# The first up factors in two halves of row tiles, on two DMA queues

## The chip, the cores and the metric

The kernel runs on one core of one Trainium2 chip. The metric is the device time of one execution in microseconds (us). Below, TensorE is PE (its weight loads are PEld), VectorE is DVE, ScalarE is ACT, GpSimd is POOL and SyncE is SP; a letter q behind a name (SPq, ACTq, DVEq) is that engine's sequencer, which issues DMAs and loads registers.

## What is computed

Each of 32 batch rows x[b] (128 tokens x 128 features, fp32) goes through a two-layer block whose weights are corrected by low-rank factors, a common pair and one pair of the expert that the row's number itok[b] names:

```
hidden = x @ wi.T  + 2 * (x @ common_wi_a.T) @ common_wi_b.T + 2 * (x @ experts_wi_a[e].T) @ experts_wi_b[e].T
hidden = relu(hidden)                                    # 128 x 512
out    = hidden @ wo.T + 2 * (hidden @ common_wo_a.T) @ common_wo_b.T + 2 * (... experts_wo_a[e], experts_wo_b[e])
result = x + out
```

B = 32 rows, D = 128, F = 512, rank R = 16 for both pairs, E = 8 experts.

## The kernel before

The kernel first merges the weights and then runs every row through them. The factors of one expert and the common ones make a stack of 32 rows (TILE_ROWS, 16 own and 16 common), so the product of such a stack (32 x 128 by 32 x 512) is that expert's whole correction. Four stacks lie in one 128-row tensor: round 0 holds experts 0 to 3, round 1 experts 4 to 7. In the rows of the profile the stacks of the first layer are `upf_sb` (host tensors up_0 and up_1, 320 KB each), those of the second layer are `down_sb` (down_0) and a part of `next_sb`, which also holds wi and the first two rows.

What happens at the start, engine by engine:

- **SP** issues, in this order and with no wait, up_0, up_1, wi_rows_down (into next_sb), xt_1, wo_t, xt_2, x_0, x_1 (lines 98 to 105). Later it stores the output.
- **ACT** issues ids (the 32 expert numbers, 128 bytes) and down_0 (lines 133 and 134).
- **PE** first runs seven matmuls on constants, 512 columns each (WARM_UP, line 234), which nothing reads. Then it waits for up_0 (upf_in[0]) and makes the four products of round 0, waits for up_1 and makes the four of round 1 (line 243). Each product goes to a PSUM bank of its own: experts 0, 1, 2 to up_ps0 to up_ps2, expert 3 to wi_ps, experts 4 to 7 to low_ps0 to low_ps3. Each product is one instruction of the program and two matmul records of the profile; the four stacks of a round lie on four different row groups of the array and run side by side.
- **ACT** copies the products of experts 0, 2, 4, 6 to SBUF (line 138) and then half of expert 7's (line 141); **DVE** copies those of 1, 3, the other half of 7, and 5 (line 171), after it has loaded the numbers of the first four rows (LOADED_AHEAD, line 167) into registers. The copies count on w1_copied[0] (experts 0 to 3) and w1_copied[1] (4 to 7).
- **PE** makes the products of the second layer's factors in the same banks (line 251): for round 0 it waits for down_0 and for all four copies of w1_copied[0], for round 1 for next_sb and w1_copied[1].
- **DVE** then merges wi and a row's correction into row_w1 (line 178), **POOL** merges wo (line 128).

After that PE runs the up products of the rows (line 267, four matmuls a row), with 17 rows made ahead of the first down product, and the down products (line 277, four a row) alternate with the rest. The order on each engine is written out by hand; nothing is scheduled.

Of the kernel before, what the change touches and what calls it, by code (L numbers as in the profile page):

```python
# [3 lines left out]
B, S, D, F, R, E = 32, 128, 128, 512, 16, 8  # L4
# [3 lines left out]
ROUNDS = E // TILES  # L8
# [2 lines left out]
OUT_BUFS = 4  # L11
OUT_PAIRS = B // 2
X_HALF = B // 2
WARM_UP = (512,) * 7
FIRST = 2
EARLY = 17
SLOT_SEEN = EARLY
LOADED_AHEAD = 4
PE_LOADED_AHEAD, PE_LOADED_FROM = 12, 2
COPY_BEHIND = (1, 3, 5, 7)  # L20
FROM_PSUM = 4
# [2 lines left out]
COPIES_BEFORE_UP = (1, 2, 3)  # L24


def build(nc, xt_1, xt_2, x_0, x_1, ids, up_0, up_1, down_0, wi_rows_down, wo_t, out):
    F32, I32 = mybir.dt.float32, mybir.dt.int32
    ALU, ACT = mybir.AluOpType, mybir.ActivationFunctionType

# [2 lines left out]
    with ctx:  # L33
        def sb(name, shape, dt=F32):
            return ctx.enter_context(nc.sbuf_tensor(name, shape, dt))
# [4 lines left out]
        def sem(name):  # L40
            return ctx.enter_context(nc.semaphore(name))

        ids_sb = sb("ids_sb", [1, B], I32)
        xt_rest = sb("xt_rest", [128, B - FIRST, S])
        x_sb = sb("x_sb", [128, B, D])
        wo_sb = sb("wo_sb", [128, CH, D])


        upf_sb = sb("upf_sb", [128, ROUNDS, D + F])
        down0_sb = sb("down0_sb", [128, F + D])  # L50

        next_sb = sb("next_sb", [128, NEXT])
# [1 line left out]
        xt_first = next_sb[:, F:F + FIRST * S].rearrange("p (j t) -> p j t", j=FIRST)  # L54

        def upf(r):
            return upf_sb[:, r, :]

        def downf(r):
            return next_sb[:, F + FIRST * S:NEXT] if r else down0_sb[:, :]  # L60
# [12 lines left out]
        up_ps = [bank(f"up_ps{k}") for k in range(SLOTS)]  # L73
        wi_ps = bank("wi_ps")

        ids_in, next_in, wo_in, down0_in = sem("ids_in"), sem("next_in"), sem("wo_in"), sem("down0_in")
        upf_in = [sem(f"upf_in{r}") for r in range(ROUNDS)]
        xt_in = [sem(f"xt_in{k}") for k in range(2)]
        x_in = [sem(f"x_in{k}") for k in range(2)]

# [11 lines left out]
        def table_bank(e):  # L92
            return (up_ps + [wi_ps] + low_ps)[e]

        with nc.Block() as block:
            @block.sync
            def _(sp):
                sp.dma_start(upf(0), up_0).then_inc(upf_in[0], 16)
                sp.dma_start(upf(1), up_1).then_inc(upf_in[1], 16)
                sp.dma_start(next_sb[:, :], wi_rows_down).then_inc(next_in, 16)  # L100
                sp.dma_start(xt_rest[:, 0:EARLY - FIRST, :], xt_1).then_inc(xt_in[0], 16)
                sp.dma_start(wo_sb[:, :, :], wo_t).then_inc(wo_in, 16)
                sp.dma_start(xt_rest[:, EARLY - FIRST:, :], xt_2).then_inc(xt_in[1], 16)
# [26 lines left out]

            @block.scalar
            def _(act):
                act.dma_start(ids_sb[:, :], ids).then_inc(ids_in, 16)
                act.dma_start(downf(0), down_0).then_inc(down0_in, 16)

                for e in (0, 2, 4, 6):
                    act.wait_ge(w1_product, e + 1)
                    act.activation(w1[:, e, :], table_bank(e)[:, :], ACT.Copy).then_inc(w1_copied[e // TILES], 1)  # L138

                act.wait_ge(half_copied, 1)  # L140
                act.activation(w1[:, 7, HALF:F], table_bank(7)[:, HALF:F], ACT.Copy)\
                    .then_inc(w1_copied[1], 1)

                def copy_w2(e):
                    act.wait_ge(w2_product[e // TILES], e % TILES + 1)
                    act.activation(w2_raw[:, e, :], table_bank(e)[:, :], ACT.Copy, scale=ALPHA).then_inc(w2_copied, 1)  # L146

                def relu(j):
                    act.wait_ge(up_product, j + 1)
                    act.activation(hidden[:, j, :, :].rearrange("p c t -> p (c t)"), up_ps[j % SLOTS][:, :],  # L150
                                   ACT.Relu).then_inc(hidden_made, 1)

                for e in range(TILES):
                    copy_w2(e)
                for j in range(B):
                    relu(j)
                    if j == 0:

                        act.wait_ge(w2_copied, TILES)
                        act.activation(wi_ps[:, :], wi_sb, ACT.Copy).then_inc(wi_copied, 1)  # L160
                    if j in COPY_BEHIND:
                        copy_w2(TILES + COPY_BEHIND.index(j))

            @block.vector
            def _(dve):
                def load_expert(j):
                    return dve.value_load(ids_sb[0:1, j:j + 1], min_val=0, max_val=E - 1)

                def copy_w1(e, columns, copied):
                    dve.wait_ge(w1_product, e + 1)  # L170
# [2 lines left out]
                def make_row_w1(j):  # L173
# [3 lines left out]
                    for cols in (slice(0, HALF), slice(HALF, F)) if j == 0 else (slice(0, F),):  # L177
# [12 lines left out]
                        merge.then_inc(row_w1_made, 1)  # L190
                    if j + LOADED_AHEAD < B:
                        experts.append(load_expert(j + LOADED_AHEAD))

# [5 lines left out]
                                      low_ps[n % TILES][:, 0:2 * D].rearrange("p (r d) -> p r d", r=2),  # L199
                                      x_sb[:, 2 * n:2 * n + 2, :], ALU.add).then_inc(out_made, 1)  # L200

                dve.wait_ge(ids_in, 16)
                experts = [load_expert(j) for j in range(LOADED_AHEAD)]
                copy_w1(1, F, w1_copied[0])
                copy_w1(3, F, w1_copied[0])
# [22 lines left out]
            def _(pe):  # L228
# [3 lines left out]

                for columns in WARM_UP:
                    pe.matmul(low_ps[3][:, 0:columns], ones(128), ones(columns), start=True, stop=True)  # L234

                def load_expert(j):
                    return pe.value_load(ids_sb[0:1, j:j + 1], min_val=0, max_val=E - 1)

                for r in range(ROUNDS):
                    pe.wait_ge(upf_in[r], 16)  # L240
                    for i in range(TILES):
                        tile = slice(i * TILE_ROWS, (i + 1) * TILE_ROWS)
                        pe.matmul(table_bank(r * TILES + i)[:, :], upf(r)[tile, 0:D], upf(r)[tile, D:D + F],  # L243
                                  start=True, stop=True).then_inc(w1_product, 1)
# [47 lines left out]
                for j in range(EARLY):  # L292
                    if j == FIRST:
                        pe.wait_ge(xt_in[0], 16)
                        pe.wait_ge(ids_in, 16)
                    up(j)
                    if PE_LOADED_FROM <= j < PE_LOADED_FROM + PE_LOADED_AHEAD:
                        experts.append(load_expert(j - PE_LOADED_FROM))
# [64 lines left out]
```

## Time and profile before

| | |
|---|---|
| median of 3 runs | 69.53 us (69.44 to 69.88) |
| the profiled execution | 70.05 us |
| its span on the core | 68.8 us |
| PE matmul busy | 65.4 us, 95% of the span |
| PE weight load busy | 61.1 us, 89% |
| DVE, ACT, POOL busy | 30.1, 26.7, 10.1 us |
| chain that ended last | PE 89%, DMA 5%, DVE 2% |

The span is the stretch from the first to the last instruction; the execution's time holds 1.25 us around it. Matmul records overlap where row groups run side by side, and their ends are modelled. The chain that ended last is followed back from the last instruction to what released each step. A landing is the moment at which a transfer's semaphore has its full count.

### The profile page before, as it was taken

The page shows a single profiled execution, that of the slowest core. Times are in us where ns is not written, and L with a number is a line of the kernel's source. Part 1 is how long each engine was busy: PE and PEld are TensorE (multiplying, and loading weights), DVE is VectorE, ACT ScalarE, POOL GpSimd, SP SyncE. Part 2 cuts the span into 40 slices and gives each one's busy share as a digit, 9 for nine tenths or more (in the row PEclk, how much of TensorE's full clock was granted, in tenths as well). Part 3 has the DMA queues.
Part 4 walks back from the last instruction along what each step waited for, and adds up shares of the span by engine and source line. Part 5 has one row for each costly group of instructions (what it writes and reads, how often), then busy time and mean ns, then how long its engine had stood idle before and what let it go on. Part 6 is the DMA issues. An engine that isn't in the chain of part 4 may idle for free.

```text
span 68.8 us, 1754 instructions
## 1 busy us (share of the span) xinstructions
PE 65.4 (95%) x599; PEld 61.1 (89%) x599; DVE 30.1 (44%) x54; ACT 26.7 (39%) x47; POOL 10.1 (15%) x12
## 2 busy tenths in 40 slices
PE   5998799999999999999999999999999999999980
PEld 2232799999999999999999999999999999999970
DVE  0005986976877572531523514505415325202040
ACT  0706899988866663303303213023033032031100
POOL 1000003999994000000000000000000000000000
PEclk9999999999999999999999999999999999999999
DMA  0999999996000000102112022022021020220222
GB/s 0 246 421 427 429 421 430 429 429 276 14 0 0 0 10 0 53 23 76 35 51 76 0 76 76 10 76 76 1 76 45 31 83 7 72 81 0 76 76 76
DMA packets 3753, 8.23 MB, mean 120 GB/s; under 512 B 418, under 2 KB 2594, under 8 KB 3490
## 3 DMA queue, kind: packets, MB, share of 16 engines
q1 hardware_dynamic: 3600, 7.80, 29.7%
q10 hardware_dynamic: 146, 0.33, 1.2%
q8 instruction: 5, 0.08, 0.5%
q14 instruction: 2, 0.02, 0.1%
HBM read 6.03 MB, written 2.10 MB: 118 GB/s over the span
## 4 chain that ended last, share of the span: by engine, by line
PE 89%; DMA 5%; DVE 2%; issue 0%
PE up_ps L267 42%; PE low_ps L277 40%; DMA upf_sb<-up 5%; PE up_ps L243 3%; DVE w L171 2%; PE up_ps L251 2%; PE low_ps L251 1%; PE up_ps L277 1%; DVE out_sb L224 0%; PE wi_ps L243 0%; PE wi_ps L251 0%
## 5 line engine op out<-in xcount | busy, mean ns | idle before, releaser
L150 ACT ACTIVATE hidden<-up_ps 128x512 f32<-128x512 f32 x32 | 19.1, 598 | 32.4 <-PE up_ps L267 32.2
L277 PE MATMUL low_ps<-w,hidden 128*128 x248 | 30.1, 275 | 0.0
L267 PE MATMUL up_ps<-xt_rest,row_w 128*128 128x128 f32 x240 | 29.3, 275 | 0.0
L277 PEld LDWEIGHTS low_ps<-w,hidden 128*128 128x128 f32 x248 | 28.9, 192 | 0.0
L267 PEld LDWEIGHTS up_ps<-xt_rest,row_w 128*128 128x128 f32 x240 | 28.0, 192 | 0.0
L178 DVE SCALAR_TENSOR_TENSOR row_w<-w,wi_ps 128x512 f32<-128x512 f32 x28 | 19.1, 683 | 3.9 <-PE up_ps L267 1.9
L198 DVE TENSOR_TENSOR out_sb<-low_ps,x_sb 128x256 f32<-128x256 f32 x15 | 6.4, 425 | 25.9 <-PE low_ps L277 25.9
L128 POOL TENSOR_TENSOR w<-w_raw,wo_sb 128x512 f32<-128x512 f32 x8 | 9.9, 1275 | 11.0 <-DVE row_w L178 11.0
L234 PE MATMUL low_ps<-const-bfloat16-1.0 128*128 128x512 bf16 x7 | 3.1, 627 | 0.8 <-PEq L356 0.8
L171 DVE COPY w<-up_ps 128x512 f32<-128x512 f32 x1 | 0.7, 692 | 5.9 <-PE wi_ps L243 5.9
L178 DVE SCALAR_TENSOR_TENSOR row_w<-w,next_sb 128x512 f32<-128x512 f32 (+1 forms) x5 | 2.8, 584 | 0.4
L234 PEld LDWEIGHTS low_ps<-const-bfloat16-1.0 128*128 128x128 bf16 x7 | 0.9, 138 | 2.1 <-issue 2.1
L146 ACT ACTIVATE w_raw<-low_ps 128x512 f32<-128x512 f32 x4 | 2.4, 594 | 0.0
L251 PEld LDWEIGHTS up_ps<-down_sb 32*128 32x128 f32 x24 | 1.0, 186 | 1.4 <-issue 1.4
L138 ACT ACTIVATE w<-up_ps 128x512 f32<-128x512 f32 x2 | 1.1, 594 | 2.9 <-PE wi_ps L243 2.9
L267 PE MATMUL up_ps<-next_sb,row_w 128*128 128x128 f32 x16 | 2.1, 281 | 0.0
L267 PEld LDWEIGHTS up_ps<-next_sb,row_w 128*128 128x128 f32 x16 | 1.9, 191 | 0.1
L138 ACT ACT_TABLE_LOAD x1 | 1.3, 1283 | 1.7 <-PEq L356 1.7
L243 PE MATMUL up_ps<-upf_sb 32*128 32x512 f32 x6 | 1.8, 996 | 0.1
L243 PE MATMUL wi_ps<-upf_sb 32*128 32x512 f32 x2 | 1.8, 993 | 0.0
L251 PE MATMUL up_ps<-down_sb 32*128 32x128 f32 x24 | 1.2, 282 | 0.6 <-DVE w L171 0.6
L146 ACT ACTIVATE w_raw<-up_ps 128x512 f32<-128x512 f32 x3 | 1.6, 598 | 0.3 <-PE wi_ps L251 0.3
(22 smaller groups left out, 14.2 us busy)
## 6 DMA issues: line engine op xcount, KB each, us to landing
x_sb<-x SPq DMA_DIRECT2D x2, 1024.0 KB, 12.9
xt_rest<-xt SPq DMA_DIRECT2D x2, 960.0 KB, 8.3
out<-out_sb SPq DMA_DIRECT2D x15, 128.0 KB, 1.7
next_sb<-wi_rows_down SPq DMA_DIRECT2D x1, 704.0 KB, 5.6
upf_sb<-up SPq DMA_DIRECT2D x2, 320.0 KB, 3.6
down_sb<-down ACTq DMA_DIRECT2D x1, 320.0 KB, 4.2
wo_sb<-wo_t SPq DMA_DIRECT2D x1, 256.0 KB, 7.6
out<-out_sb SPq DMA_DIRECT2D x2, 64.0 KB, 1.5
```

Source lines behind the costliest of these rows:

```text
L128: pool.tensor_tensor(w2[:, e, :, :].rearrange("p c d -> p (c d)"), w2_raw[:, e, :], wo_sb[:, :, :].rearrange("p c d -> p (c d)"), ALU.add) ...
L138: act.activation(w1[:, e, :], table_bank(e)[:, :], ACT.Copy).then_inc(w1_copied[e // TILES], 1)
L146: act.activation(w2_raw[:, e, :], table_bank(e)[:, :], ACT.Copy, scale=ALPHA).then_inc(w2_copied, 1)
L150: act.activation(hidden[:, j, :, :].rearrange("p c t -> p (c t)"), up_ps[j % SLOTS][:, :], ACT.Relu).then_inc(hidden_made, 1)
L171: dve.tensor_copy(w1[:, e, 0:columns], table_bank(e)[:, 0:columns]).then_inc(copied, 1)
L178: merge = dve.scalar_tensor_tensor(out=row_w1[:, j % SLOTS, cols], in0=w1[:, bass.ds(experts[j], 1), cols].rearrange("p e f -> p (e f)"), ...
L198: dve.tensor_tensor(out_sb[:, n % OUT_BUFS, :, :], low_ps[n % TILES][:, 0:2 * D].rearrange("p (r d) -> p r d", r=2), x_sb[:, 2 * n:2 * n + ...
L234: pe.matmul(low_ps[3][:, 0:columns], ones(128), ones(columns), start=True, stop=True)
L243: pe.matmul(table_bank(r * TILES + i)[:, :], upf(r)[tile, 0:D], upf(r)[tile, D:D + F], start=True, stop=True).then_inc(w1_product, 1)
L251: product = pe.matmul(table_bank(r * TILES + i)[:, c * D:(c + 1) * D], downf(r)[tile, c * 128:(c + 1) * 128], downf(r)[tile, F:F + D], sta ...
L267: product = pe.matmul(up_ps[j % SLOTS][:, c * S:(c + 1) * S], row_w1[:, j % SLOTS, c * 128:(c + 1) * 128], xt(j), start=True, stop=True)
L277: product = pe.matmul(into, hidden[:, j, c, :], w2[:, bass.ds(experts[j], 1), c, :].rearrange("p e d -> p (e d)"), start=(c == 0), stop=(c ...
```

## The change

up_0 becomes two tensors. up_0_low has row tiles 0 and 1 (64 partitions, experts 0 and 1) and 32 more columns, whose first row holds the expert numbers as raw bits; up_0_high has row tiles 2 and 3. SP issues the low half where it issued up_0, ACT issues the high half where it issued ids, and the transfer of ids is gone. PE waits for the low half ahead of tile 0 and for the high half ahead of tile 2. DVE waits for the low half ahead of its first register load, and loads 2 numbers ahead, not 4. PE's own wait for ids is gone. The last of the seven constant matmuls has 128 columns, not 512.

```diff
-WARM_UP = (512,) * 7
+WARM_UP = (512,) * 6 + (128,)
-LOADED_AHEAD = 4
+LOADED_AHEAD = 2
...
-        ids_sb = sb("ids_sb", [1, B], I32)
-        upf_sb = sb("upf_sb", [128, ROUNDS, D + F])
+        up0_sb, up1_sb = sb("up0_sb", [128, D + F + B]), sb("up1_sb", [128, D + F])
+        ids_sb = up0_sb[0:1, D + F:].bitcast(I32)
...
-                sp.dma_start(upf(0), up_0).then_inc(upf_in[0], 16)
-                sp.dma_start(upf(1), up_1).then_inc(upf_in[1], 16)
+                sp.dma_start(up0_sb[0:64, :], up_0_low).then_inc(up0_in[0], 16)
+                sp.dma_start(upf(1), up_1).then_inc(up1_in, 16)
...
-                act.dma_start(ids_sb[:, :], ids).then_inc(ids_in, 16)
+                act.dma_start(up0_sb[64:128, 0:D + F], up_0_high).then_inc(up0_in[1], 16)
                 act.dma_start(downf(0), down_0).then_inc(down0_in, 16)
...
-                dve.wait_ge(ids_in, 16)
+                dve.wait_ge(up0_in[0], 16)
...
                 for r in range(ROUNDS):
-                    pe.wait_ge(upf_in[r], 16)
+                    if r == 1:
+                        pe.wait_ge(up1_in, 16)
                     for i in range(TILES):
+                        if r == 0 and i % 2 == 0:
+                            pe.wait_ge(up0_in[i // 2], 16)
...
                     if j == FIRST:
                         pe.wait_ge(xt_in[0], 16)
-                        pe.wait_ge(ids_in, 16)
```

On PE, from its first instruction to the first product of down factors (up_ps<-upf_sb are experts 0 to 2, wi_ps<-upf_sb is expert 3, low_ps<-upf_sb are 4 to 7), the program before has

```order
L234 MATMUL low_ps<-const-bfloat16-1.0 128x512 x7
L243 MATMUL up_ps<-upf_sb 128x512 [waits upf_in0]
L243 MATMUL up_ps<-upf_sb 128x512 x2
L243 MATMUL wi_ps<-upf_sb 128x512
L243 MATMUL low_ps<-upf_sb 128x512 [waits upf_in1]
L243 MATMUL low_ps<-upf_sb 128x512 x3
L251 MATMUL up_ps<-down_sb 128x128 [waits w1_copied0,down0_in]
```

and the changed program has

```order
L235 MATMUL low_ps<-const-bfloat16-1.0 128x512 x6
L235 MATMUL low_ps<-const-bfloat16-1.0 128x128
L248 MATMUL up_ps<-up_sb 128x512 [waits up0_in0]
L248 MATMUL up_ps<-up_sb 128x512
L248 MATMUL up_ps<-up_sb 128x512 [waits up0_in1]
L248 MATMUL wi_ps<-up_sb 128x512
L248 MATMUL low_ps<-up_sb 128x512 [waits up1_in]
L248 MATMUL low_ps<-up_sb 128x512 x3
```

The order of the products is the same; a second wait stands ahead of expert 2's, and the last constant matmul is a quarter as long.

On DVE, the start of the program before (ids_sb is the row of expert numbers, w<-up_ps the copy of expert 1, w<-wi_ps that of expert 3):

```order
L167 TENSOR_LOAD ids_sb [waits ids_in]
L167 ISA x2
L167 TENSOR_LOAD ids_sb
L167 ISA x2
L167 TENSOR_LOAD ids_sb
L167 ISA x2
L167 TENSOR_LOAD ids_sb
L167 ISA x2
L171 COPY w<-up_ps 128x512 [waits w1_product]
L171 COPY w<-wi_ps 128x512 [waits w1_product]
```

and the same place of the changed program:

```order
L168 TENSOR_LOAD up_sb [waits up0_in0]
L168 ISA x2
L168 TENSOR_LOAD up_sb
L168 ISA x2
L172 COPY w<-up_ps 128x512 [waits w1_product]
L172 COPY w<-wi_ps 128x512 [waits w1_product]
```

Two register loads instead of four now stand behind the landing of the low half and ahead of the copy of expert 1.

## Rows read from the trace of the kernel before

**Rows 1.** The page's first line: the span and the number of instructions.
```profile
span 68.8 us, 1754 instructions
```

**Rows 2.** Chain that ended last, in order of time: start us, us, what.
```profile
0.74 3.20 DMA upf_sb<-up
...
5.88 1.28 DVE w L171 x2
...
9.48 16.27 PE up_ps L267 x144
```

**Rows 3.** Busy time by stretch: stretch, length, each engine (instructions), clock, DMA share, GB/s.
```profile
9.40:66.90 57.50, 57.44 (x516) 57.25 (x512) 26.57 (x48) 22.15 (x40) 9.90 (x8) 1.00 0.23 90
```

**Rows 4.** Timeline of the first DMA issues: start us, us, engine, line, out<-in.
```profile
0.73 0.51 ACTq L133 DMA_DIRECT2D ids_sb<-ids  x1
0.74 0.38 SPq L98 DMA_DIRECT2D upf_sb<-up  x1
1.17 0.43 SPq L99 DMA_DIRECT2D upf_sb<-up  x1
1.27 0.37 ACTq L134 DMA_DIRECT2D down_sb<-down  x1
1.65 0.42 SPq L100 DMA_DIRECT2D next_sb<-wi_rows_down  x1
```

**Rows 5.** DVE's register loads by line, up to 14 us: ns min/median/max, first and last start.
```profile
L167 DVEq TENSOR_LOAD <-ids_sb x11: 297/303/554, 1.9 to 13.4; - x11
L167 DVEq FUSED_REGOPS  x11: 183/190/197, 2.5 to 13.7; - x11
```

**Rows 6.** Issue to landing by tile: upf_sb (two transfers), down_sb, next_sb, xt_rest (two).
```profile
DMA to landing us min/median/max: 3.2/3.6/4.1
...
DMA to landing us min/median/max: 4.2/4.2/4.2
...
DMA to landing us min/median/max: 5.6/5.6/5.6
...
DMA to landing us min/median/max: 7.4/8.3/9.2
```

**Rows 7.** Busy time by stretch of the first transfers, columns as in group 3.
```profile
0.75:1.75 1.00, 0.98 (x3) 0.43 (x4) 0.00 (x0) 0.08 (x1) 0.00 (x0) 1.00 0.05 5
1.75:2.75 1.00, 1.00 (x4) 0.30 (x2) 0.00 (x0) 1.00 (x1) 0.00 (x0) 1.00 0.84 172
2.75:3.25 0.50, 0.50 (x2) 0.15 (x1) 0.00 (x0) 0.20 (x1) 0.00 (x0) 1.00 1.00 348
...
4.00:5.00 1.00, 1.00 (x4) 0.50 (x8) 0.00 (x0) 0.00 (x0) 0.00 (x0) 1.00 1.08 429
```

**Rows 8.** Timeline of PE's matmuls from the constant ones to the second down products.
```profile
0.77 3.15 PE L234 MATMUL low_ps<-const-bfloat16-1.0 128*128 128x512 bf16 x7 [0.77 <-PEq L356]
...
3.98 1.23 PE L243 MATMUL up_ps<-upf_sb 32*128 32x512 f32 x3
...
5.00 0.79 PE L243 MATMUL up_ps<-upf_sb 32*128 32x512 f32 x3
...
5.62 1.03 PE L243 MATMUL low_ps<-upf_sb 32*128 32x512 f32 x8
...
8.30 1.17 PE L251 MATMUL low_ps<-next_sb 32*128 32x128 f32 x32
```

**Rows 9.** Timeline of ACT's and DVE's copies of the first products.
```profile
5.82 1.08 ACT L138 ACTIVATE w<-up_ps 128x512 f32<-128x512 f32 x2 [2.86 <-PE wi_ps L243]
5.86 0.69 DVE L171 COPY w<-up_ps 128x512 f32<-128x512 f32 x1 [5.86 <-PE wi_ps L243]
6.47 0.68 DVE L171 COPY w<-wi_ps 128x512 f32<-128x512 f32 x1
6.79 1.09 ACT L138 ACTIVATE w<-low_ps 128x512 f32<-128x512 f32 x2
...
7.74 0.42 ACT L141 ACTIVATE w<-low_ps 128x256 f32<-128x256 f32 x1
```

More of the change, by code:

```diff
@@ L24, with build @@
 COPIES_BEFORE_UP = (1, 2, 3)
-def build(nc, xt_1, xt_2, x_0, x_1, ids, up_0, up_1, down_0, wi_rows_down, wo_t, out):
+def build(nc, xt_1, xt_2, x_0, x_1, up_0_low, up_0_high, up_1, down_0, wi_rows_down, wo_t, out):
     F32, I32 = mybir.dt.float32, mybir.dt.int32
@@ L56, in upf @@
         def upf(r):
-            return upf_sb[:, r, :]
+            return up1_sb[:, :] if r else up0_sb[:, 0:D + F]
         def downf(r):
@@ L74, in build @@
         wi_ps = bank("wi_ps")
-        ids_in, next_in, wo_in, down0_in = sem("ids_in"), sem("next_in"), sem("wo_in"), sem("down0_in")
-        upf_in = [sem(f"upf_in{r}") for r in range(ROUNDS)]
+        next_in, wo_in, down0_in = sem("next_in"), sem("wo_in"), sem("down0_in")
+        up0_in, up1_in = [sem(f"up0_in{h}") for h in range(2)], sem("up1_in")
         xt_in = [sem(f"xt_in{k}") for k in range(2)]
@@ L166, in load_expert @@
                 def load_expert(j):
-                    return dve.value_load(ids_sb[0:1, j:j + 1], min_val=0, max_val=E - 1)
+                    return dve.value_load(ids_sb[:, j:j + 1], min_val=0, max_val=E - 1)
                 def copy_w1(e, columns, copied):
@@ L236, in load_expert @@
                 def load_expert(j):
-                    return pe.value_load(ids_sb[0:1, j:j + 1], min_val=0, max_val=E - 1)
+                    return pe.value_load(ids_sb[:, j:j + 1], min_val=0, max_val=E - 1)
                 for r in range(ROUNDS):
-                    pe.wait_ge(upf_in[r], 16)
+                    if r == 1:
+                        pe.wait_ge(up1_in, 16)
                     for i in range(TILES):
+                        if r == 0 and i % 2 == 0:
+                            pe.wait_ge(up0_in[i // 2], 16)
                         tile = slice(i * TILE_ROWS, (i + 1) * TILE_ROWS)
@@ L342 @@
     wi_and_rows = [np.asarray(L0_cond_wi).T, x[0:FIRST].transpose(2, 0, 1).reshape(128, -1)]
+    number_rows = np.zeros((64, B), np.int32)
+    number_rows[0] = np.asarray(itok_B_0_7)
+    number_rows = number_rows.view(np.float32)
     arrays = {
@@ L348 @@
         "x_1": lay(x[X_HALF:B].transpose(1, 0, 2)),
-        "ids": lay(np.asarray(itok_B_0_7).reshape(1, B)),
-        "up_0": lay(up_factors[0]),
+        "up_0_low": lay(np.concatenate([up_factors[0, 0:64], number_rows], 1)),
+        "up_0_high": lay(up_factors[0, 64:128]),
         "up_1": lay(up_factors[1]),
```

## The prediction

> **What bounds the kernel now.** I read the span first [rows 1], then the chain that ended last in order of time [rows 2], then the stretch behind it by engine [rows 3]. The reader is to see two parts. From 9.40 to 66.90 us PE is busy for 57.44 of 57.50 us [rows 3]: in this part PE waits for nobody, and nothing in the change touches its work. Ahead of it lies a start of 9.4 us in which PE waits. The chain there [rows 2] is: the transfer of up_0, 0.74 to 3.94 us; the products of round 0 (3.98 to 5.79 [rows 8]); two DVE copies, 5.88 to 7.16; then the down-factor products; and from 9.48 the rows' up products. So whatever comes earlier in this start, at the place where the last of its strands meets, comes off the end one for one, and the largest conceivable gain is small.
>
> Which strands meet? PE's down-factor products of round 0 need the copies of experts 0 to 3; those of round 1, which start at 8.30 right behind round 0's [rows 8], need ACT's five copies, which end at 7.74 + 0.42 = 8.16 [rows 9]. Strand A goes through expert 1's product, then DVE's copies of 1 and 3 back to back. Strand B goes through round 1's products (end 5.62 + 1.03 = 6.65 [rows 8]) and ACT's copies of 4, 6 and half of 7, from 6.79 [rows 9]. The two are only about 0.1 us apart (8.16 against 8.30), which will cap the gain.
>
> **The landing of the low half.** up_0 is issued at 0.74 [rows 4] and lands 3.2 us later at 3.94 [rows 2, 6]. By the DMA rates [rows 7], 5 KB move up to 1.75 us, 172 KB up to 2.75 and 348 x 0.5 = 174 KB up to 3.25. That is 351 KB by 3.25, so the 328,000 bytes of up_0 are through at about 3.2, and the landing comes 0.75 us behind. The low half is 64 x 672 x 4 bytes = 172 KB. If its packets all went ahead of the high half's, they would be through at about 2.75 and land at 2.75 + 0.75 = 3.5: 0.45 earlier. If the packets of the two queues take turns from the first one on, the low half is through when everything is, and lands at 3.94 or some hundredths later: gain nothing. The nearest row of two transfers on the two queues is up_1 on SP's (issued 1.17, lands 4.1 later at 5.27) beside down_0 on ACT's (1.27 + 4.2 = 5.47) [rows 4, 6]: they end 0.2 apart, so they took turns. That speaks for the late end. Against it speaks the slow stretch: from 1.75 to 2.75 the rate is 172 GB/s where 429 is reached later [rows 7], so there the bandwidth isn't what limits one transfer, and a second one beside it needn't take half. If in that stretch each half gets what up_0 got alone, the low half is through by 2.75 too. I take 0.2 us of the 0.45, a little on the late side of the middle, so a landing at about 3.75.
>
> The Trainium skill (DMA: Bandwidth & Descriptors, Rules for kernel authors) says of two transfers to disjoint partition halves "Don't bother — they serialize", since both spread over the same 16 engines. The pair up_1 and down_0 agrees with it, the slow stretch at 172 GB/s is what it doesn't speak of. By the rule alone the landing doesn't move and the sum is 69.53; by my reading of the rows it moves by 0.2.
>
> **The high half and what stands behind it on ACT's queue.** It takes the place of ids at 0.73. ids' issue took 0.51 us as the first on ACT [rows 4], up_0's on SP 0.38; the high half falls between, and down_0 stays at about 1.2 to 1.3. High lands between 3.7 and 4.1. It carries experts 2 and 3. DVE copies 3 only behind 1, 0.61 us later (5.86 to 6.47 [rows 9]), ACT copies 2 behind 0. So a high half up to about 0.5 us behind the low one costs nothing on strand A. down_0 landed at 5.47 and is needed at 7.16, cover 1.7 us.
>
> **The products of round 0.** Their columns run slowly at first. The first four passes take 3.98 to 5.00 us and the second four to 5.79, together 1.81; round 1's eight equal ones take 1.03 in all [rows 8]. The page prints a granted clock of 1.00 for all stretches, but the constant matmuls give 7 x 512 columns in 3.15 us, 1.1 to 1.2 columns per ns: that is the level of 1.2 GHz, and round 1 runs at 2.4. So the clock rises during round 0. If it rises at the same moment as now, products that start 0.2 us earlier run 0.2 us more at the low level and end only about 0.1 us earlier; if the rise moves along, the whole 0.2. I take 0.15 for strand A: copies of 1 from 5.71, of 3 until 7.0, the down products behind it.
>
> **Strand B.** Round 1 needs up_1. It now lands at 5.27; its products begin at 5.62, when the array is free of round 0 [rows 8]. In the change the number of bytes ahead of it is the same, but ACT's queue has more to give from the start, so up_1 shares more with down_0 and lands between 5.27 and 5.47 (when both are through today). Weight load and first column take 0.3 us, which gives 5.6 to 5.8 by this bound; freed by round 0 the array could start at 5.5. Taken: 5.55, ending 0.07 earlier. ACT begins expert 4's copy 0.14 us behind the end of round 1 (6.65 to 6.79), being occupied with copy 2; this slack of about 0.08, beside a usual 0.06 from a product's end to its copy (5.79 to 5.86 [rows 8, 9]), lets ACT come 0.07 + 0.08 = 0.15 earlier. That fits strand A. With the 0.1 between 8.16 and 8.30 the cap is about 0.25 us, whatever the low half does.
>
> **What costs nothing.** DVE's register loads take 303 ns each (the first 554) and 190 ns of register work behind each [rows 5]. Before, four started at 1.9, when ids had landed; now two start at 3.75 and are through 0.55 + 0.19 + 0.30 + 0.19 = 1.23 us later, near 5.0; the copy they stand ahead of starts at 5.7. Cover about 0.7 us; if the low half landed at 4.3 it would still hold. Four loads behind the same landing would take 2 x 0.49 more, to 5.96, and hold up strand A by 0.25: so LOADED_AHEAD = 2 pays for moving the numbers. In the loop one number is still loaded per row, ahead of its use, behind a PE-bound stage. PE's wait for ids is dropped at a point when ids had been there for 9 us. The shorter last constant matmul: 384 of 3,584 columns, 384 / 3,584 x 3.15 = 0.34 us, so PE is free at 3.6, not 3.92. Without it a landing at 3.75 would be lost to the queue ahead. next_sb lands at 1.65 + 5.6 = 7.25 [rows 4, 6] and is needed at 8.2, xt_1 lands 7.4 us after an issue at about 2.1, 9.5, and is needed at about 11: bytes ahead of them are the same (4 KB more), both stay covered.
>
> **Sum.** Profiled execution: span 68.8 - 0.15 = 68.65, time 70.05 - 0.15 = 69.90. That execution is 0.52 above the median of the runs, so on the median: 69.53 - 0.15, about 69.4.
>
> **The rivals.**
> 1. *The halves take turns on the DMA engines and nothing lands earlier.* For it: up_1 and down_0, 0.2 apart. Against: the slow stretch. PE then waits from 3.6 to 3.98. Time 69.5. Chance 0.25.
> 2. *Strand B takes over.* up_1 lands 0.3 later than now, at 5.57 (both queues through together, and a bit more): round 1 ends at 6.9, ACT's copies shift by 0.15 to 0.2, minus the 0.1 of slack. Time 69.6, up to 69.9. Decides from an up_1 landing of about 5.45. Chance 0.1.
> 3. *The clock rises later.* The constant matmuls end 0.34 us earlier; if the low half isn't earlier too, PE stands idle for 0.4 us instead of 0.06 just ahead of the rise, with half of its row groups idle for a while when only the low half is there. Should the chip then hold the low level past round 0, round 1 takes 1.8 us instead of 1.03, and the 2.1 us of down-factor products up to 9.4 near twice as long: +1 to +2.8 us, time 70.5 to 72.3, say 71.5. It decides from a rise later than about 5.8 us. For it: the rise falls within round 0, so there is little to spare. Against: the idle time is small against the 3.15 us of work ahead of it. The Trainium skill (TensorE: Matmul & The Clock Gate, The HAM clock gate) says that sustained activity releases the throttle; the rows agree in that the first 3.15 us of work run at the low level, and no row shows what an idle 0.4 us would do. Chance 0.05.
> 4. *More than the cap*: low lands at 3.5, up_1 no later, the rise of the clock moves along: 0.3 to 0.45 us. Time 69.15. Chance 0.1. A gain above 0.7 us would need the clock to rise earlier by itself: 0.04 more.
>
> The main forecast, 69.25 to 69.47, has 0.45; 0.01 is left for what I haven't thought of.
>
> **How the numbers follow.** 1% of 69.53 is 0.7 us, about what a measurement of this kernel can tell from no change. Faster by more takes the last case of rival 4: 0.04. Slower by more takes the clock, 0.05, and what I haven't thought of: 0.06. The rest, 0.90, is within 1%. The range holds the main forecast and rivals 1, 2 and most of 4: from 69.1 (the full 0.45) to 69.85 (rival 2's end), which also takes in that the runs before lie from 69.44 to 69.88.
>
> **What would show it.** In the changed kernel's profile: the low half's issue to landing about 3.0 us (3.75), the high half's 3.1 to 3.3; the constant matmuls end at 3.6 and the first product starts at 3.8; DVE's first copy at about 5.7 and ACT's expert 4 copy at 6.65; the last ACT copy ends at about 8.0; the stage of up products starts at 9.33, not 9.48, and takes as long as before. The loads on DVE end before 5.2. Wrong would be: a low landing at 3.9 or later (rival 1), ACT idle ahead of the copy of expert 4 with up_1 as the releaser of round 1 (rival 2), or passes of round 1 that last 1 us each (rival 3).

## The result and the profile after

| | before | changed |
|---|---|---|
| median | 69.75 us (69.44 to 70.20, 6 runs) | 70.92 us (70.41 to 73.95, 6 runs) |
| ratio, 95% interval | | 1.0142 [1.0098, 1.0185] |
| profiled execution, span | 70.05, 68.8 us | 70.91, 69.6 us |
| up stage begins (x144 in the chain) | 9.48 us | 10.33 us |

The changed kernel is slower by 1.4%. The forecast was 69.4 us with a range to 69.85. In two later comparisons the same program came out at 1.0231 [1.0176, 1.0287] and at 0.9993 [0.9926, 1.0059]; the second figure rests on the four lowest of twelve executions. The ratios leave out executions that lie more than about 1.5% above the fastest of the same kernel, and the changed kernel's own executions are spread more widely than that, so where it matters all of them are listed.

The page of the changed kernel, its first line:

```profile
span 69.6 us, 1753 instructions
```

The chain that ended last, in order of time (start us, us, what); it answers to [rows 2]:

```profile
0.74 0.58 ACTq L134
...
1.35 6.87 DMA down_sb<-down
...
8.27 0.39 PE up_ps L256 x3
...
9.44 0.89 PE low_ps L256 x32
```

The chain no longer goes through the first factors at all. It goes through ACT's sequencer, which is busy issuing the high half, and then through down_0, which ACT issues second and which is on its way for 6.87 us (4.2 before, [rows 6]). It lands at 8.22. The first DMA issues, which answer to [rows 4]:

```profile
0.74 0.54 SPq L99 DMA_DIRECT2D up_sb<-up_low  x1
0.74 0.58 ACTq L134 DMA_DIRECT2D up_sb<-up_high  x1
1.34 0.56 SPq L100 DMA_DIRECT2D up_sb<-up  x1
1.35 0.83 ACTq L135 DMA_DIRECT2D down_sb<-down  x1
1.95 0.42 SPq L101 DMA_DIRECT2D next_sb<-wi_rows_down  x1
```

An issue of 64 partitions takes 0.54 to 0.58 us where one of 128 took 0.38, and the next one on each queue takes 0.56 and 0.83. PE and the copies, which answer to [rows 8, 9]:

```profile
0.77 2.83 PE L235 MATMUL low_ps<-const-bfloat16-1.0 128*128 128x512 bf16 x7 [0.77 <-PEq L364]
3.63 1.39 PE L248 MATMUL up_ps<-up_sb 32*128 32x512 f32 x5
...
5.01 1.30 PE L248 MATMUL low_ps<-up_sb 32*128 32x512 f32 x8
5.13 0.69 DVE L172 COPY w<-up_ps 128x512 f32<-128x512 f32 x1 [5.13 <-PE up_ps L248]
5.74 0.68 DVE L172 COPY w<-wi_ps 128x512 f32<-128x512 f32 x1
...
7.14 0.39 ACT L142 ACTIVATE w<-low_ps 128x256 f32<-128x256 f32 x1
...
8.27 0.39 PE L256 MATMUL up_ps<-down_sb 32*128 32x128 f32 x3 [1.96 <-DMA down_sb<-down]
```

The two strands came earlier, by more than forecast: DVE's copies end at 6.42 instead of 7.16, ACT's last at 7.53 instead of 8.16. Then PE stands idle until 8.27 for down_0. (The products were fast from the first one on in this execution, 587 to 692 ns a pass, which will matter.) The tile views of up_sb, down_sb and next_sb give issue to landing (min/median/max), as in [rows 6]:

```profile
DMA to landing us min/median/max: 2.8/3.5/3.6
...
DMA to landing us min/median/max: 6.9/6.9/6.9
...
DMA to landing us min/median/max: 6.5/6.5/6.5
```

The low half lands at 3.58, the high half at 4.28, up_1 near 4.97, next_sb at 1.95 + 6.5 = 8.4. Behind 10.33 the up and down stages take as long as before. (One of the six executions took 73.95 us; it has no trace, and its mean granted clock on record is 0.977 where the others have 1.000. A trace below shows what such a figure goes with.)

### The profile page after: what moved, and what is told of

The parts are those of the page before. It is cut to its first block, busy times and chain, and to the rows that moved or that the text cites. A ratio compares the mean times of both kernels' runs of the same rounds, so it can differ in the third digit from the quotient of the medians.

```text
span 69.6 us, 1753 instructions
## 1 busy us (share of the span) xinstructions
PE 64.9 (93%) x599; PEld 61.1 (88%) x599; DVE 30.2 (43%) x54; ACT 26.9 (39%) x47; POOL 10.1 (15%) x12
## 4 chain that ended last, share of the span: by engine, by line
PE 85%; DMA 10%; ACTq 1%; DVE 0%; issue 0%
PE up_ps L272 41%; PE low_ps L282 40%; DMA down_sb<-down 10%; PE up_ps L256 2%; PE up_ps L282 1%; PE low_ps L256 1%; ACTq L134 1%; DVE out_sb L225 0%; PE wi_ps L256 0%
## 5 line engine op out<-in xcount | busy, mean ns | idle before, releaser
L235 PE MATMUL low_ps<-const-bfloat16-1.0 128*128 128x512 bf16 (+1 forms) x7 | 2.8, 581 | 0.8 <-PEq L364 0.8
L248 PE MATMUL up_ps<-up_sb 32*128 32x512 f32 x6 | 1.8, 640 | 0.0
L248 PEld LDWEIGHTS up_ps<-up_sb 32*128 32x128 f32 x6 | 0.6, 182 | 1.0 <-DMA up_sb<-up_low 0.6
```

## The experiments

Theory Q: the late down_0, second on ACT's queue, is the cost. Theory C, later called W: it is the moment at which TensorE's clock rises. W+ adds to W what the split does: PE idle for longer ahead of the low half, and then half of its row groups in use. Each run's "up stage" is the start of the x144 piece in its own chain, and "round 1" the median time of a pass of experts 4 to 7 (a pass is one matmul record of 512 columns): near 588 ns when the clock is at the high level, 1,056 when it is at the low one. A ratio compares with the kernel before in the same comparison.

### First group: is it down_0?

The kernel before, unchanged.

> The kernel before, unchanged, with a second profile. What is asked: do the landings (up_0 3.94, down_0 5.47, next_sb 7.25 us) and the pace of round 0's products (998 ns a pass) repeat? Theory Q (the change's cost lies in the late landing of down_0 on ACT's queue) expects down_0 to land below 6 us again and a time of 69.4 to 69.9. Theory C (what differs between the two programs is when the clock rises in the profiled execution) allows round 0's passes to come out at 590 to 690 ns here too, with a time still near 69.7.

Measured: 70.06 us, 0.9997 [0.9933, 1.0061]. Up stage 9.62, up_0 lands at 4.12, round 1 588 ns.

The changed kernel with down_0 moved to SP:

```diff
                 sp.dma_start(upf(1), up_1).then_inc(up1_in, 16)
+                sp.dma_start(downf(0), down_0).then_inc(down0_in, 16)
...
-                act.dma_start(downf(0), down_0).then_inc(down0_in, 16)
```

> The changed kernel, but down_0 is issued by SP, between up_1 and wi_rows_down; ACT issues only the high half. Theory Q: every engine then takes down_0 ahead of next_sb's larger packets; it lands at about 5.5 to 6 us, PE's down products start at about 6.5 to 6.9 and the time is 68.8 to 69.4, below the kernel before. Next to bind is next_sb (7.3 to 8.4). Theory R (the cost is the queue of SP: issues slowed from 0.38 to 0.54 us, all landings late on some DMA engines whoever issues down_0): down_0 still lands beyond 7 us, the time stays at 70.5 to 71.

Measured: 71.48 us, 1.0174 [1.0084, 1.0264]. Both theories miss. down_0 lands in time (1.95 + 4.6 = 6.6) and the time is worse. Its tile view of up_sb:

```profile
L248 PE MATMUL low_ps<-up_sb x8: 1056/1056/1056, 5.9 to 7.3; 32*128 32x512 f32 x8
```

All of round 1 ran at the low level; before, it took 588 ns a pass [rows 8]. The up stage begins at 11.02.

The changed kernel with up_0 whole, the numbers in it, on SP:

```diff
-                sp.dma_start(up0_sb[0:64, :], up_0_low).then_inc(up0_in[0], 16)
+                sp.dma_start(up0_sb[:, :], up_0).then_inc(up0_in[0], 16)
...
-                act.dma_start(up0_sb[64:128, 0:D + F], up_0_high).then_inc(up0_in[1], 16)
```

> The changed kernel with up_0 in one transfer of 128 partitions on SP, the expert numbers in its extra columns; ACT issues only down_0, as its first. The short constant matmul and the two register loads ahead stay. Theory Q: ACT's queue is free for down_0, which lands at 5.0 to 5.6; up_0 lands near 3.9; time 69.4 to 69.8, as before. Theory N (the numbers in the first transfer, the loads behind it or the shorter constant matmul cost the time): 70.3 or more.

Measured: 70.44 us (70.32, 70.39, 70.48, 71.79), 1.0046 [0.9972, 1.0119]. By the expectation's bounds that is theory N's, but the kernel before beside it had 70.15, and the difference isn't clear of noise. down_0 lands at 4.9, but up_0 only at 4.7, with down_0 beside it from the start; up stage 9.81.

The same with a spare transfer ahead of down_0:

```diff
+                act.dma_start(spare_sb[64:128, :], up_1[64:128, :]).then_inc(spare_in, 16)
                 act.dma_start(downf(0), down_0).then_inc(down0_in, 16)
```

> The same as the run with up_0 whole, with one more transfer that nothing needs: ACT first loads 64 partitions x 640 of up_1 into a spare buffer (164 KB), then down_0. Theory Q: a transfer of half an up tensor ahead of down_0 on ACT's queue, with equal transfers on SP's at the same time, is enough to make down_0 land at 7 to 8.3 us; time 70.3 to 71. The bytes alone (164 KB at 429 GB/s, 0.38 us) would give a landing of about 5.9, and no loss, since down_0 is wanted at 7.1.

Measured: 70.97 us (70.31, 70.39, 71.55, 72.25); the ratio, 1.0039 [0.9943, 1.0135], rests on the lower two. The profile is of the slowest. down_0's landing moves from 4.9 to 7.0 (1.32 + 5.7), so a transfer ahead of it does make it late. But PE was still at round 1, at 1,136 ns a pass, until 8.98, and didn't wait for down_0: up stage 11.68. Four executions spread over 1.9 us: something else varies.

### Second group: the constant work

The kernel before with the short last constant matmul:

```diff
-WARM_UP = (512,) * 7
+WARM_UP = (512,) * 6 + (128,)
```

> The kernel before with one edit: the last constant matmul has 128 columns instead of 512. Theory W (the shorter constant work makes the clock rise later in a share of the executions, as in the run with down_0 on SP, where passes of 1,056 ns went on until 7.3 us): the median rises by 0.3 to 1.3 us and the spread widens. Theory Q (the change's cost is down_0 on ACT's queue): nothing moves, within 0.2 us of before.

Measured: 70.15 us beside 70.13, 1.0037 [0.9998, 1.0077]. By itself the edit costs at most a few tenths; up_0 landed at 3.80, PE was idle for 0.2 us.

The changed kernel with the long one (`WARM_UP = (512,) * 7`):

> The changed kernel with the constant matmuls of before (seven of 512 columns). Theory W: it comes back to within 0.4 us of the kernel before, although down_0 lands late. Theory Q: down_0 still lands at 7 to 8.3 us, PE's down products start at its landing and the time stays 70.6 to 71.2.

Measured: 70.62 us, 1.0067 [1.0021, 1.0113]; thirteen executions, eleven from 69.81 to 70.95, two at 73.11 and 73.78. The profiled one is the slowest, with down_0 landing at 1.35 + 8.3 = 9.7. Its stretches (columns as in [rows 3], the clock is the third figure from the end):

```profile
8.00:9.00 1.00, 0.00 (x0) 0.00 (x0) 0.36 (x1) 0.40 (x2) 0.00 (x0) 1.00 1.03 424
9.00:10.00 1.00, 0.27 (x4) 0.28 (x8) 0.00 (x0) 0.00 (x0) 0.00 (x0) 0.65 0.96 379
10.00:11.00 1.00, 1.00 (x24) 1.00 (x28) 0.85 (x3) 0.00 (x0) 0.00 (x0) 0.50 1.14 466
```

PE had nothing to do from 7.3 us on, the granted clock fell to 0.50, and the down products ran at the low level: up stage 13.19. So a late down_0 costs in two ways, the wait itself and, when it is long, the clock. Over this whole execution the mean granted clock is 0.976. The same figure stands on record for the 73.11 us execution here and 0.977 for the 73.95 us one of the first comparison, so a fall of the clock is their likely cause too; no execution of the kernel before has it. The time came out 0.49 above the kernel before (70.13), just beyond the 0.4 of theory W and at the low edge of theory Q's range.

Both halves on SP, down_0 alone on ACT:

```diff
                 sp.dma_start(up0_sb[0:64, :], up_0_low).then_inc(up0_in[0], 16)
+                sp.dma_start(up0_sb[64:128, 0:D + F], up_0_high).then_inc(up0_in[1], 16)
...
-                act.dma_start(up0_sb[64:128, 0:D + F], up_0_high).then_inc(up0_in[1], 16)
```

> The changed kernel with both halves issued by SP, low and then high; ACT issues only down_0, first. Theory Q: down_0 lands at 4.9 to 5.6 us as in the run with up_0 whole. The low half then has ACT's down_0 beside it and lands at 3.7 to 4.0. Time 69.7 to 70.2 if the clock rises by 5.5, that is 0.6 or more below the changed kernel. Theory W: no better than the changed kernel's 70.9, since PE's idle time ahead of round 0 is as long.

Measured: 72.20 us (71.01 to 72.78); the ratio, 1.0227 [1.0113, 1.0342], rests on the two lowest of six. The low half lands at 4.5, the high one at 5.4, up_1 at 6.7, though down_0 is there at 3.8. Round 1 1,054 ns, up stage 11.56. As theory W expected, and worse.

down_0 on SP and the long constant work together:

> Both suspects taken away: down_0 issued by SP behind up_1, and the long constant work. If Q and W are both at work this is the one that comes to or below the kernel before: 69.2 to 69.9, with down_0 landing below 6.6 us and passes of round 0 that turn fast by 5.5 us. If neither suspect is the cause (the two issues side by side, or the smaller packets of the halves, slow every landing), it stays above 70.5.

Measured: 70.69 us, 1.0132 [1.0063, 1.0201]. That is the last case of the expectation, above 70.5, so on the median these two edits don't remove the cost. The profile is of the fastest execution (70.28) and close to before's (round 1 588 ns, up stage 9.70, down_0 at 6.1); no trace shows what the others did. The low half landed at 3.89, no earlier than up_0 whole, the high half at 4.6: the split itself brings nothing here either.

### Third group: the wait for down_0 taken away

The changed kernel, unchanged:

> The changed kernel, unchanged, beside the three below and with a second profile. Theory Q (down_0, behind the high half on ACT's queue, lands late and PE's down products start at its landing): down_0 lands at 6.9 to 9.7 us again, after the last copy of experts 0 to 3, and the time is 70.5 to 71.2. Rival L (the low half's landing is what sets the end, as before): PE's down products follow DVE's copy of expert 3 by 0.1 us.

Measured: 71.58 us, 1.0231 [1.0176, 1.0287], all six from 71.20 to 71.64. down_0 landed at 1.34 + 4.6 = 6.0 this time, and nobody waited for it; the expectation of theory Q failed. Its chain:

```profile
0.74 3.15 DMA up_sb<-up_low
...
3.94 1.71 PE up_ps L248 x3
...
6.50 1.57 PE low_ps L248 x7
8.07 0.35 PE up_ps L256 x4
...
9.56 1.06 PE low_ps L256 x32
```

and its tile view of up_sb:

```profile
L248 PE MATMUL low_ps<-up_sb x8: 1056/1056/1056, 5.8 to 7.2; 32*128 32x512 f32 x8
```

and ACT's copies of experts 4 and 6 in its timeline:

```profile
7.75 1.08 ACT L139 ACTIVATE w<-low_ps 128x512 f32<-128x512 f32 x2 [0.62 <-PE low_ps L248]
```

Both rounds ran at the low level. PE went from round 1 straight into the down products (8.07), the first of them at the low level too, so the chain stays on PE. ACT waited 0.62 us for round 1 and began its copies at 7.75 instead of 6.79 [rows 9], but that isn't on the chain here. Up stage 10.62.

Without the wait:

```diff
-                pe.wait_ge(down0_in, 16)
...
-                                                downf(r)[tile, c * 128:(c + 1) * 128], downf(r)[tile, F:F + D],
+                                                factors[tile, c * 128:(c + 1) * 128], factors[tile, F:F + D],
```

where factors is up_1's tile in round 0.

> The changed kernel with all its transfers, but the down products of round 0 are made from up_1's factors, which are there, and PE waits for down_0 nowhere: the computation of the second layer's first four experts is wrong by that, its work and its times are the same. Theory Q: PE's down products start right behind DVE's copy of expert 3; next_sb (landed at 8.41 in the changed kernel) is next to bind; the up stage starts 0.7 to 0.9 us earlier and the time is 69.8 to 70.2, level with before. If the time stays at 70.7 or more, the late down_0 is not what the change costs.

Measured: 71.45 us, 1.0217 [1.0159, 1.0274], level with its partner. Theory Q as the main cause is refuted: down_0 landed at 8.6 in this profile and the kernel didn't wait, yet it began its up stage at 10.94, with round 1 at 1,056 ns a pass.

The kernel before with down_0 on SP (the same edit as above):

> The kernel before with down_0 issued by SP between up_1 and wi_rows_down; ACT issues only the 128 bytes of ids. It is the partner of the run that did the same to the changed kernel (1.7% slower than before). If splitting up_0 is what makes the landings late there, this one is level with before, 69.6 to 70.2, with up_0 landing at 3.8 to 4.1, up_1 below 5.1, down_0 near 5.6, next_sb near 7.3. If putting all on one queue costs by itself, it is 70.5 or more.

Measured: 70.65 us, 1.0086 [1.0042, 1.0130]. That is just inside the expectation's last case: next_sb, behind it, landed at 8.8 and PE waited for that. Moving down_0 to SP isn't free either.

The changed kernel with up_1 second on ACT and down_0 second on SP:

```diff
-                sp.dma_start(upf(1), up_1).then_inc(up1_in, 16)
+                sp.dma_start(downf(0), down_0).then_inc(down0_in, 16)
...
-                act.dma_start(downf(0), down_0).then_inc(down0_in, 16)
+                act.dma_start(upf(1), up_1).then_inc(up1_in, 16)
```

> The changed kernel with up_1 and down_0 changed about: SP issues low, down_0, wi_rows_down; ACT issues high, up_1. Theory Q in its general form (whatever stands second on ACT's queue behind the high half lands late on a few DMA engines, since it takes turns there with the larger packets of next_sb): now up_1 lands at 6 us or later, round 1's products and ACT's copies of 4 to 7 wait for it, time 70.5 to 71.5. If only down_0 itself is at fault: 69.8 to 70.2.

Measured: 71.80 us (70.57 to 73.40), without a ratio; three of the six have a mean granted clock of 0.976. up_1 landed at 1.34 + 4.8 = 6.1, as theory Q's general form said, and round 1 ran at 1,056 ns: up stage 10.92. It doesn't tell theory Q and theory W apart.

### Fourth group: the clock, made and unmade

The changed kernel once more:

> The changed kernel, unchanged, as partner of the next two and with a third profile. Theory W+ (the split leaves PE idle longer and then, until the high half is there, half in use, just when the clock would rise; with the shorter constant work the rise then comes some 3.5 us later in most executions): passes of 1,056 ns in round 1, 70.9 to 71.6 us. Theory Q (late down_0) expects PE's down products to start at down_0's landing.

Measured: median 71.09 us. All twelve: 69.59, 69.71, 69.77, 70.38, 70.68, 70.89, 71.29, 71.41, 71.43, 71.44, 71.48, 72.00, beside a kernel before of 69.53 to 70.53. Three lie at the low end of the kernel before's range, six at 71.29 and above, and three between. The ratio, 0.9993 [0.9926, 1.0059], rests on the four lowest and doesn't show the rest. The profiled execution, 69.71 us, is one of the fast three. Its passes and its chain:

```profile
L248 PE MATMUL low_ps<-up_sb x8: 587/588/692, 5.3 to 6.1; 32*128 32x512 f32 x8
L248 PE MATMUL up_ps<-up_sb x6: 588/640/862, 4.0 to 5.2; 32*128 32x512 f32 x6
```

```profile
0.73 3.22 DMA up_sb<-up_low
3.98 0.56 DVEq L168
...
4.87 0.30 DVEq L168
...
5.50 1.30 DVE w L172 x2
```

The clock was up in the middle of the first passes (862 ns), down_0 landed at 6.0, and the up stage began at 9.14, 0.34 us before that of [rows 2]. The low half had landed at 3.95, as late as up_0 whole: this gain is the clock's, not the split's. DVE's two register loads (3.98 to 5.45) are now on the chain.

The long constant work beside its partner:

> The changed kernel with seven constant matmuls of 512 columns, again, now beside the changed kernel itself. Theory W+: round 1's passes take 588 ns in the profile, and the time is 0.5 to 1.0 us under its partner's, 70.3 to 70.8; what is left over the kernel before is the high half's late landing (4.3 to 4.7). Theory Q: level with its partner.

Measured: 71.12 us (70.29 to 71.72), 1.0123 [1.0045, 1.0202]. Not the 0.5 to 1.0 us that theory W+ expected: the median is level with its partner's 71.09, as theory Q said. With the second group's 1.0067 the effect of these 384 columns in the changed kernel isn't settled. In its profile the rise falls into round 1 (587 to 829 ns), up stage 9.95.

The half-used array filled:

```diff
+                            if i == 2:
+                                pe.matmul(low_ps[3][:, 0:512], ones(128)[64:128, :], ones(512)[64:128, :], start=True, stop=True)
                             pe.wait_ge(up0_in[i // 2], 16)
```

> The changed kernel with one more constant matmul, of 64 rows and 512 columns on the two row groups that wait for the high half, between expert 1's product and the wait for it. It runs beside the products of experts 0 and 1. If it is the half-used array that holds the clock down (W+), part or all of the 0.5 to 1.0 us comes back, although PE's idle time ahead of the first product is as before; if only the idle time counts, or the constant work in sum, it stays at 70.9 to 71.6.

Measured: 70.36, 70.42, 73.44, 73.67, 74.00 and 173.13 us. The profiled execution is the fastest, with the clock high from the first product on (587 to 692 ns a pass). Where the slow ones spent their time no trace shows: inconclusive.

The kernel before with five constant matmuls:

```diff
-WARM_UP = (512,) * 7
+WARM_UP = (512,) * 5
```

> The kernel before with five constant matmuls instead of seven: PE is idle from about 3.1 to 3.9 us. Nothing is split and no queue differs. Theory W+: the same late rise in most executions, passes of 1,056 ns through round 1, 70.9 to 71.6 us: the whole of the change's cost made by the constant work alone. Theory Q and all theories of queues: 69.8 to 70.3, as the kernel before.

Measured: 71.13 us, 1.0155 [1.0099, 1.0211]. Theory W+ is borne out, the queue theories are off by 1 us: nothing is split and the program issues the same transfers, and a cost as large as the change's is there. Its timeline of PE:

```profile
0.77 2.29 PE L234 MATMUL low_ps<-const-bfloat16-1.0 128*128 128x512 bf16 x5 [0.77 <-PEq L356]
4.01 1.23 PE L243 MATMUL up_ps<-upf_sb 32*128 32x512 f32 x3 [0.94 <-DMA upf_sb<-up]
...
6.12 2.03 PE L243 MATMUL low_ps<-upf_sb 32*128 32x512 f32 x8
```

and its chain:

```profile
6.12 2.07 PE low_ps L243 x8
8.20 1.07 ACT w L138 x2
9.27 0.28 ACT w L141
```

up_0 landed as ever, after 0.94 us of idle PE; then round 0 took 2.1 us instead of 1.81 and round 1 2.03 instead of 1.03, and strand B carried that to PE. Up stage 10.86. (up_1 landed at 6.1 here, 5.27 in the first profile of the kernel before; round 0 itself went on until 6.10, so the landing held up round 1 by little.)

### Fifth group: PE kept busy until the halves are there

Eight constant matmuls (`WARM_UP = (512,) * 8`) in the changed kernel,

> The changed kernel with eight constant matmuls of 512 columns, so that PE works on constants until about 4.35 us, when the low half is there and the high half nearly. Theory W+ (idle time and a half-used array ahead of the rise delay it): no execution at the late level; all within 69.6 to 70.7, median 69.9 to 70.3, round 1's passes at 588 ns. It gives up 0.4 us of the low half's earliness. If the late level stays (70.9 and more in half of the executions), something else of the split holds the clock down.

measured 70.48 us, 1.0039 [0.9991, 1.0087]: ten of twelve from 69.70 to 70.66, one at 71.66, one at 72.49 (mean granted clock 0.976). The changed kernel itself wasn't run beside it; in the third group it had six of six at 71.20 or above, in the fourth six of twelve at 71.29 or above. Nearly all of the late level is gone, though the median lies above theory W+'s 69.9 to 70.3 and two executions outside its bounds. The profile: PE works on constants until 4.35, round 1 588 ns, up stage 9.90. And in the kernel before,

> The kernel before with eight constant matmuls of 512 columns. Round 0 begins at 4.35 instead of 3.98 and the rise stays near 5.4, so of the 0.37 us about half is lost: 69.9 to 70.3 by theory W+, with a spread no wider than before's. If the constant work of before is already enough there is nothing to win; if its slower executions (70.3 to 70.6) come from a late rise too, they vanish.

measured 70.07 beside 70.00 us, 1.0019 [0.9974, 1.0063]: nothing won, and its slower executions (70.49 to 70.86) haven't vanished. The profile is of the slowest. PE works on constants until 4.34 and goes into round 0 without a gap, and still the clock rises later than the 5.4 expected. The tile view of upf_sb:

```profile
L243 PE MATMUL low_ps<-upf_sb x8: 588/776/974, 6.2 to 7.0; 32*128 32x512 f32 x8
L243 PE MATMUL up_ps<-upf_sb x6: 1056/1136/1217, 4.3 to 5.3; 32*128 32x512 f32 x6
```

All of round 0 is at the low level and round 1 partly: up stage 10.29. So idle time isn't the only thing that moves the rise; part of it differs from execution to execution. No version beat the kernel before.

Laid side by side, the twenty profiles say more about the constant work than any one comparison. Eight have seven or eight full constant matmuls, four with up_0 whole and four with the halves: in none is a pass of round 1 longer than 974 ns. Twelve have fewer such columns ahead of the first product: in seven of them round 1's median pass is 1,054 to 1,136 ns, in five it is 587 or 588. The late rise was seen only behind shorter constant work, but not always there.

## Why the prediction was wrong

**What held.** The stretch behind the start is bound by PE in every profile, and what the start loses or gains comes off the end: span minus up stage is 59.3 us before (68.8 - 9.48) and after (69.6 - 10.33). The two strands as described: DVE's copies set the end in the two profiles of the kernel before. Rival 1's statement that nothing lands earlier: the low half came at 3.58 in the first profile, but at 3.89 to 4.06 in the ten later ones of the split on two queues, against 3.80 to 4.12 for up_0 whole with ids apart (six profiles). And the high half came at 4.3 to 4.7, 0.3 to 0.7 later than up_0 whole; I had said 3.7 to 4.1. The traces' records of single packets show where my sum went wrong. The low half's first packet starts at 2.06 or 2.07 us in all eleven profiles, that of the whole up_0 at 1.74 to 1.76 in the six, so 0.3 us were lost ahead of it. Then 30 to 54 packets of ACT's queue start before the low half's last one ends, at 3.14 to 3.42 and not at 2.75. The Trainium skill's "Don't bother" (DMA: Bandwidth & Descriptors, Rules for kernel authors) agrees with these landings; my reading of the slow stretch as room for a second transfer, the step that was to bring the gain, has no support in them.

**The step that failed: "the products of round 0".** I took it that the clock rises near where it does now, or moves along with the work, and gave its later rise (rival 3) a chance of 0.05 because the idle 0.4 us was "small against the 3.15 us of work ahead of it". That mechanism is the largest part of the cost where a trace shows the usual time of 71.2 us and above. Of six profiles with the short constant work and the halves on two queues, four (the second of the changed kernel, down_0 on SP, the run without the wait, up_1 and down_0 changed about) had round 1 at 1,056 ns or more throughout, as had the run with both halves on SP (1,054 in the median); neither profile of the kernel before did. The price was in the forecast's bounds: +1.1 us of up stage (10.62 against 9.48) for "+1 to +2.8". Rival 3 had the place right too: round 1 and the first down products at the low level, on PE itself, which in this profile never waits for a copy. What was wrong is the weight. I had read the rise to fall within round 0; so little to spare spoke for a much larger chance, and the 384 columns that I took off the constant work as if they were free ("without it a landing at 3.75 would be lost") were part of what had kept it there. Cutting 1,024 columns from the kernel before does the same by itself (1.0155), cutting 384 barely (1.0037, none of twelve executions above 70.55): with the whole up_0 PE is then idle for 0.2 us, in five of those six profiles for 0.34 to 0.45 us, and until the high half is there two of four row groups are idle too. How much each of these weighs is open. Restoring the 384 columns gave 1.0067 and 1.0123, and filling up to 4.35 us 1.0039; in the profiles of the last two the up stage still began at 9.95 and 9.90. There the passes turn fast later than in the kernel before, expert 1's product ends later, and DVE's first copy starts at 6.25 and 6.29 instead of 5.88. The Trainium skill (TensorE: Matmul & The Clock Gate, The HAM clock gate) says that sustained activity releases the throttle. The runs agree in that behind only five constant matmuls the low level lasted until about the end of round 1; why equal work in equal programs saw the rise at different moments they don't show.

**The second step: "down_0 ... cover 1.7 us".** On ACT's queue down_0 now stands behind 164 KB instead of 128 bytes, and I moved its issue but not its landing. It landed at 6.0 to 6.2 in five profiles of the split kernel with down_0 on ACT, but at 8.2, 8.6 and 9.7 in three others, beyond the 7.16 up to which the cover reached. In the first profile this alone carries the +0.85 us, while the clock was early. The program had the warning, unread: next_sb's rows of 5,632 bytes follow on SP's queue beside down_0's of 2,560 on ACT's. No run tried it, but the packet records show the two taking turns. In the profile with the landing at 9.7, down_0's last five rows end at 7.88, 8.19, 8.50, 8.81 and 9.12 us, 0.31 apart, about one packet of each kind (102 and 215 ns), while next_sb's rows go on until 9.33; in the one without the wait the last ones are 0.31 apart too. Where down_0 landed at 6.0, its last row ended at 5.46 or 5.65, soon after next_sb's first had started (5.24, 5.20). Why the same program leaves so many of down_0's rows behind in one execution and not in another stays open. As the cause of the median it was refuted: without the wait the time stayed at 71.45, level with the 71.58 beside it.

**Sizes of other terms.** The register loads: 1.23 us forecast, 3.98 to 5.45 = 1.47 measured, and "cover 0.7 us" holds only while round 0 is slow; with the early clock they set DVE's first copy at 5.50. The issue of the high half: 0.58, not between 0.38 and 0.51, and down_0's 0.83 instead of 0.37. next_sb: 8.4 in the first profile instead of 7.25; it was issued 0.3 us later, and the same packet records show it taking turns with down_0.

**What stays open.** In the first comparison, with a median of 70.92, the one trace (70.91) shows the late down_0 and an early clock; in the later one at 71.58 it shows the late clock. Which share of the changed kernel's executions falls to the late rise, which to a late down_0: only one execution of each run has a trace. How far the wait, the half-used row groups and the shorter constant work each delay the rise. And what the 73 us executions of the half-filled kernel are.

## What to carry to other kernels

- Constant matmuls ahead of the real ones may not be free to trim: here 1,024 columns less cost 1.5%. If the timing of passes shows that the clock rises just inside the first real work, ask what happens when it comes later, and price the whole next stage at the low level.
- Two halves on two queues needn't land earlier by the split; here they didn't in ten of eleven profiles. Count every transfer that the second half pushes back on the other queue, down to who waits for it.
- One profile is one execution. Three profiles of the same changed program had their up stages at 10.33, 10.62 and 9.14 us, each from another cause; repeat the profile before you explain a 1% difference by one chain. The chain of the first one here pointed at down_0, and taking that wait away gained nothing.

## What the runs showed that was not expected

- With an identical program the first products ran at the high level from 3.63 us on, from within the first passes, or not before the end of round 1; even in the kernel before the up stage began at 9.48 and at 9.62.
- A 64-partition transfer takes longer to issue (0.54 us) than a 128-partition one (0.38 us), and the issues right behind it are slower (0.56 and 0.83 us).
- After PE had been without work from 7.3 to 9.7 us the granted clock fell to 0.50, in the middle of the start; down_0 landed 2.5 us beyond the 7.16 at which it is needed, and with the clock this made 3.7 us (up stage 13.19).
